# VectorE instead of GpSimd multiplies the probabilities by the reciprocal sums in every token step

## The edit

In steps 3 to 15 the two multiplications into `p_pair` move from GpSimd, where they stood at the head of the step, to VectorE, which makes them behind `weigh_experts` and ahead of `combine`, with the function that it already used from step 16 on. GpSimd's function goes.

```diff
@@ VectorE, step
                 at(3, prob_inverse)
                 at(3, prob_inverse_own)
                 at(6, weigh_experts)
-                if n >= TILES:
-                    at(3, normalise)
+                at(3, normalise)
                 at(6, combine)
                 at(6, note_token)
                 at(1, rope_products)
@@ GpSimd
-            def normalise(t):
-
-                pool.wait_ge(s["rinv_ready"], t + 1)
-                wait(pool, s["pT_ready"], t)
-                for i in range(2):
-                    G.tensor_tensor(p_pair[:, :, i], prob[:], rinv_own[:, i].unsqueeze(2).to_broadcast(
-                        [P, HEADS, SEQ]), ALU.mult).then_inc(s["p_pair_ready"], 1)
-
             def step(tile, seen, n):
                 late, now = n - STAGES, n - STAGES + 1
                 drained = n > TILES + 2
-                if tile(3) is not None and n < TILES:
-                    normalise(tile(3))
                 if 0 <= late and not drained:
                     scatter(late, 2, TOPK)
```

## What the kernel has to compute

```python
h = patches @ W.T + b
# attention on layernorm(h): q, k, v; q and k rotated
att = einsum('bhqd,bhkd->bhqk', q, k) * D ** -0.5
att = softmax(where(causal, att, -inf), axis=-1)     # exp, sum, times 1/sum
h = h + (att @ v) @ W_proj + b_proj
# feed-forward on layernorm(h): rmsnorm, gate, top 4 of 16 experts,
# swiglu in each, weighted sum of the four, plus the residual
```

## Where the time went without the edit

| | before |
|---|---|
| time, median of 3 runs | 474.62 us (474.13 to 476.05) |
| the profiled execution | 473.11 us, span 471.1 us |
| busy share of the span | PE 92%, PEld 81%, ACT 66%, DVE 63%, POOL 52% |
| busy from 60 to 100 us (token phase) | of 40.00 us: PE 37.53, DVE 34.88, ACT 30.64, POOL 29.48 |
| busy from 100 to 141 us (token phase) | of 41.00 us: PE 38.37, DVE 35.48, ACT 32.13, POOL 30.90 |
| busy from 215 to 471 us (expert phase) | of 256.00 us: PE 245.04, ACT 172.32, DVE 136.92, POOL 119.77 |

### One profiled run, no edit

How to read it: one execution, slowest core, us unless ns; L and a number is a source line. 1 busy time by engine, 2 the same in 40 slices (tenths; PEclk the granted TensorE clock), 3 DMA queues, 4 the chain that set the end, 5 groups by cost and what they waited for, 6 DMA issues and landing times.

```text
span 471.1 us, 14650 instructions
## 1 busy us (share of the span) xinstructions
PE 431.3 (92%) x3878; PEld 382.9 (81%) x3879; DVE 294.6 (63%) x1018; ACT 313.1 (66%) x816; POOL 246.2 (52%) x290
## 2 busy tenths in 40 slices
PE   5888899999999679899999999999999999999990
PEld 4666677787677467789999999999999999999990
DVE  1646889888989965855555555655555555555560
ACT  1247877887788855557667766766676677667740
POOL 3224476777677667452324445555453535443553
PEclk9989999999999955999999999999999999999996
DMA  7245367766688934254332445543343334333323
GB/s 232 98 119 150 91 182 204 191 186 191 203 223 240 258 105 126 75 116 75 56 54 47 64 64 69 73 70 57 56 70 62 55 53 73 64 39 36 35 27 33
DMA packets 41722, 49.73 MB, mean 106 GB/s; under 512 B 6387, under 2 KB 32995, under 8 KB 41668
## 3 DMA queue, kind: packets, MB, share of 16 engines
q1 hardware_dynamic: 27028, 33.93, 27.0%
q0 software_dynamic: 14640, 15.16, 19.8%
HBM read 30.83 MB, written 18.23 MB: 104 GB/s over the span
## 4 chain that ended last, share of the span: by engine, by line
PE 70%; DVE 12%; issue 7%; POOL 4%; ACT 3%; DMA 2%; POOLq 1%; DVEq 0%; ACTq 0%; SPq 0%
PE bank L567 24%; PE bank L601 15%; PE bank L577 13%; PE bank L474 4%; PE bank L552 3%; PE bank L480 2%; PE bank L499 2%; POOL routed_rows L1487 1%; PE bank L500 1%; ACT p_spread L822 1%; PE bank L543 1%; PE bank L522 1%; DMA wtok_sb<-w_tok 1%; DVE stats L1148 1%; POOL p_pair L1523 1%
## 5 line engine op out<-in xcount | busy, mean ns | idle before, releaser
L567 PE MATMUL bank<-rT,w_now 128*128 128x128 f32 x912 | 120.0, 282 | 2.0 <-ACT rT L822 2.0
L567 PEld LDWEIGHTS bank<-rT,w_now 128*128 128x128 f32 x912 | 110.7, 193 | 7.8 <-ACT rT L822 2.7
L860 ACT ACTIVATE k_spread<-bank,w_now 128x128 f32<-128x128 f32 x231 | 68.1, 372 | 57.1 <-PE bank L577 57.1
L1575 POOL DMA_INDIRECT out_rows<-x_sb,row_to x40 | 64.5, 1614 | 72.7 <-DVE x_sb L1264 32.2
L822 ACT ACTIVATE w_now<-w_sb 128x1158 f32 x77 | 89.9, 1170 | 14.1 <-ACT k_spread L860 6.5
L1241 DVE TENSOR_TENSOR v_sb<-bank,w_now 128x384 f32<-128x384 f32 x77 | 42.9, 558 | 77.4 <-PE bank L577 58.8
L601 PE MATMUL bank<-w_sb,p_spread 128*128 x474 | 84.4, 327 | 0.4 <-DVE x_sb L1264 0.3
L1487 POOL DMA_INDIRECT routed_rows<-packet,row_i x64 | 64.1, 1002 | 28.6 <-issue 14.0
L601 PEld LDWEIGHTS bank<-w_sb,p_spread 128*128 128x128 f32 x474 | 76.0, 190 | 1.3 <-issue 1.1
L1254 DVE SCALAR_TENSOR_TENSOR p_spread<-k_spread,v_sb 128x384 f32<-128x384 f32 x79 | 44.2, 560 | 33.4 <-ACT k_spread L860 29.8
L577 PE MATMUL bank<-rT,w_now 64*128 64x128 f32 x912 | 61.6, 281 | 0.0
(11 more groups left out here) (239 smaller groups left out, 652.4 us busy)
## 6 DMA issues: line engine op xcount, KB each, us to landing
x_sb<-patches SPq DMA_DIRECT2D x16, 384.0 KB, 3.5
w_sb<-w SPq DMA_DIRECT2D x32, 192.0 KB
w_sb<-w SPq DMA_DIRECT2D x16, 288.0 KB
w_sb<-w SPq DMA_DIRECT2D x64, 48.0 KB
wtok_sb<-routed_rows SPq DMA_DIRECT2D x25, 106.0 KB, 2.1
out_rows<-h SPq DMA_DIRECT2D x16, 96.0 KB
routed_rows<-zero_row SPq DMA_DIRECT2D x13, 106.0 KB
x_sb<-routed_rows SPq DMA_DIRECT2D x10, 106.0 KB, 2.4
```

Of the source, the lines that this page charges most:

```text
L567: last = mm(dst[:, c * P:(c + 1) * P], w[:, a:a + P], t[:, part, :], start=(start and c == 0), stop=(not start and c == ICH - 1))
L860: last = nc.scalar.activation(gate_act[b][:, a:a + P], ps_glu[b][:, a:a + P], ACT.Silu, bias=weights_of(j, buf)[:, GLU_B + c:GLU_B + c + 1 ...
L1575: G.indirect_dma_start(out=out, out_offset=bass.IndirectOffsetOnAxis(ap=row_to[:, b % NY:b % NY + 1].bitcast(U32), axis=0), in_=y_out[b % ...
```

## Forecast, written ahead of the run

The prediction took VectorE's order of work to close the loop of 13 token steps of about 9.5 us. Path cost about zero, gains 1.4 + 0.4 us, somewhat less where another wait takes over: about 1.5 us, so 473.1 us, within 471.0 and 475.2.

## On the chip

The kernel needs nearly the same time, 0.46% less.

| | before | after |
|---|---|---|
| time, median of 20 runs each | 474.38 us | 471.72 us |
| ratio to before | | 0.9954, interval [0.9934, 0.9975] |
| the profiled execution | 473.11 us, span 471.1 us | 470.83 us, span 468.6 us |
| busy from 60 to 100 us, of 40.00 us | PE 37.53, DVE 34.88, POOL 29.48 | PE 38.91, DVE 37.46, POOL 25.80 |
| busy from 100 to 141 us, of 41.00 us | PE 38.37, DVE 35.48, POOL 30.90 | PE 40.47, DVE 38.42, POOL 28.07 |

The kernel became faster, by 0.25 to 0.66%. In the token phase VectorE is busier than it was, and so is TensorE; GpSimd does less.

What follows compares the result with a forecast made beforehand.

Steps and rivals of the forecast that it cites:

- VectorE's order of work closes the loop of a step: Token steps, period about 9.5 us: VectorE makes `xn`, TensorE and ScalarE turn and multiply it, VectorE takes the product in `rope_c`.
- idle 0.59 us ahead of `rope_c`: After the token's note VectorE idles 0.59 us; two multiplications, about 0.54 us, fit there, so path cost is about zero.
- VectorE's transpose waited for GpSimd's multiplications in 4 steps, 1.4 us in all: Token steps: VectorE's transpose waits for GpSimd's multiplications in 4 steps; the change gains these 1.4 us.
- ScalarE's 11.2 us of waiting for the roots: Token steps: earlier GpSimd roots shrink this wait, mostly slack, worth perhaps 0.4 us in one late step.
- the GpSimd time that the prediction counted as freed: Token steps: without the two multiplications GpSimd is free 1.03 us earlier per step, so its roots come earlier.
- The slower ending that it feared: Token steps: unoverlapped multiplications cost 0.11 us, delayed `combine` 0.2 us at TensorE's turn; 13 x 0.31 = 4 us, 477.2 us; slower 0.16.

## Review

### Why the prediction was right in time, and what it had wrong about the gain

The main cause of the outcome: the change takes 0.91 us out of GpSimd's work of a step. From its first scatter to the start of `rstd`, the root for `xn`, GpSimd took 7.77 us before (110.03 to 117.80) and 6.86 after (107.83 to 114.69). That work lies in a closed chain through the three engines, which made the token step longer than the 9.17 us that VectorE and TensorE need between them. Shown by putting load back: with VectorE making the product and GpSimd doing two spare multiplications at the head of its step, where the product stood, the kernel took 476.97 us beside 475.03 us before the change, ratio 1.0056 [1.0025, 1.0088], where the change by itself gives 0.9954 [0.9934, 0.9975]. Twelve token steps, from the fourth start of `rope_c` (the rotation of queries and keys, once per step) to the sixteenth, took 113.54 us with the load and 110.03 without. The spare load was 0.19 us heavier than the old one (7.96 us for the same stretch). Without that excess the chain would still need about (19.08 - 0.19) / 2 = 9.45 us per step, an estimate from two steps of 9.54 us; before the change it needed 9.41. No run took other work from GpSimd and left it the product; that test is open.

The chain closes over two steps. TensorE's values product of one step frees GpSimd for its scatters; behind the first two of them came the product, which VectorE needs for its transpose, and behind the last two come the roots of the two normalisations, which VectorE needs for `xn` and, through ScalarE's `normed`, for `packet` just ahead of it. By either way VectorE gets to `xn` later, and TensorE starts its next pass with `xn` and ends it with a values product. Before the change, by its profile, it was the way over the transpose that closed the chain: a values product ended at 99.95 us, GpSimd's product 4.19 us later, `xn` at 109.63, and the values product of the pass behind that at 118.78. That is 18.83 us for two steps, 9.41 each. Without GpSimd's product the chain over the roots would need about (19.08 - 1.10) / 2 = 8.99 us per step, an estimate from the steps of 9.54 us with the load in place and GpSimd's 7.96 and 6.86 us.

A step takes 9.17 to 9.22 us after the change, and two limits meet there. TensorE is busy for 40.47 of 41 us, and its pass from `xn` to the end of the values product takes 9.14 us. And VectorE works 6.01 us from `rope_c` to `xn`, from where TensorE's turn and product bring the next `rope_c` 3.16 us later: 9.17 us. The second is the floor. With VectorE's product moved behind `combine`, TensorE's pass took 8.98 us and TensorE waited for `xn` in every step, and the step still took 9.16 to 9.18 us.

Point by point:

- The time, 473.1 us with a range of 471.0 to 475.2, against 471.72 measured, and the direction held. The gain was forecast as 1.5 us and came out as 2.66 us between the medians, 1.2 to 3.1 us by the interval.
- That VectorE's order of work closes the loop of a step held: that loop, from `rope_c` over `xn` and TensorE to the next `rope_c`, is the 9.17 us floor.
- That VectorE has room for the two multiplications in its idle 0.59 us ahead of `rope_c`, at no cost on the path, held for this change. They occupied VectorE for 0.54 us, took 0.41 us of that idle time, and left 0.18. Cutting them to one head of twelve gained nothing (9.17 us per step, ratio 0.9960 [0.9925, 0.9994]), nor did putting them behind `combine` (0.9964 [0.9936, 0.9992]). But the price was worked out without its condition: added to the kernel before, with GpSimd's product still in the chain, the same work cost 2.81 us between the medians (477.84 and 475.03 us, ratio 1.0080 [1.0044, 1.0115]).
- "VectorE's transpose waited for GpSimd's multiplications in 4 steps, 1.4 us in all", taken as the main gain, named the right place and a size too small. In the traces eight steps gained 2.32 us (64.66 to 140.87 us before, 63.35 to 137.24 after), and in sum the transpose started 2.01 us sooner behind `rope_s`: by 0.39 to 0.50 us in four steps, and by 0.06 to 0.08 in the four others. But ending that wait alone wins nothing. With GpSimd still making the product and the wait of the transpose taken away, by moving one scatter behind it, the time was the same: ratio 0.9996 [0.9962, 1.0029].
- That ScalarE's 11.2 us of waiting for the roots "is mostly slack", worth 0.4 us in one step, was the step that failed. When the transpose's wait went with GpSimd's work unchanged, VectorE waited for `normed` by 0.20 us in nearly every steady step, and the period was 9.53 to 9.56 us. The two waits were two ends of one chain, the second close behind the first. The change ended both because it shortened the chain; the GpSimd time that the prediction counted as freed (1.03 us, of which 0.91 show in the step) was the cause of the gain, not a by-product.
- The slower ending that it feared was that a later `combine` holds up TensorE. It does, by 0.16 us per pass (9.14 us against 8.98 with the product behind `combine`), but that cost no time, as the step is 9.17 us either way.

That the time fell into the range is in part luck: the gain was put at little more than half of what came, and the prediction did not see that the way over the roots had to become shorter too.

The profiled pair agrees with the medians only in the sum. Its spans differ by 2.5 us: 0.33 us lost ahead of the first `rope_c`, 1.41 gained in the fill (from the first `rope_c` to the fourth), 2.64 gained in the twelve steps up to the sixteenth, 1.22 lost behind that. The second comes mostly with TensorE's clock, and so may the fourth. From 28 to 30 us TensorE was busy for 1.62 us before and for 1.71 us after, both at the full clock, 2.4 GHz. Then in the kernel before it was granted half of that, 1.2 GHz, for nearly all of this stretch (stretch, its length, busy time and instructions of PE, PEld, DVE, ACT and POOL, granted clock, DMA share, GB/s):

```profile
32.00:34.00 2.00, 2.00 (x11) 2.00 (x7) 0.00 (x0) 0.00 (x0) 0.00 (x0) 0.52 0.00 0
```

After the change the clock stayed full in the same stretch:

```profile
32.00:34.00 2.00, 2.00 (x14) 1.96 (x14) 0.00 (x1) 0.00 (x0) 0.00 (x0) 1.00 0.01 4
```

Behind the token phase both kernels fell to half the clock, the kernel after between 155 and 160 us and the kernel before between 160 and 165, with TensorE waiting in part (from 155 to 160 us it was busy for 3.80 of 5 us after and 3.06 before). Both were back at the full clock for good at about the same time, 187 us, and the kernel after had a stretch at 0.81 between (170 to 175 us). The kernel after is further on by then, and does more of the expert phase ahead of that. One group of 24 matrix multiplications of the expert phase (L577) in the chain of waits before:

```profile
187.66 1.54 PE bank L577 x24
```

and the same group after, at half speed:

```profile
183.84 2.86 PE bank L577 x24
```

That the loss behind the token phase comes from the change is not shown: over the profiles of the eight kernels that were run, the time behind the sixteenth `rope_c` varies from 320.95 to 322.42 us. The fill is another matter. In the three profiles in which GpSimd makes the product it took 22.80 to 24.67 us, with a granted clock of 0.72 to 0.79 between 28 and 36 us; in the five in which VectorE makes it, 21.21 to 22.04 us at a full clock. So some of the gain may lie there. From 28 us up to the first values product, ahead of the fall, TensorE's instructions start at the same spacing to 0.1 us with and without the change, and why the clock fell in one and not in the other is open.

### What to carry to other kernels

A wait that the profile names shows where time is lost; whether ending it wins that time depends on what else hangs on the same engine. Where several waits hang on one engine's order of work, follow that engine's whole chain around the loop, over as many steps as it takes to close, and compare its length per step with the next longest loop, and not only with the busiest engine's own work: here 9.41 us against 9.17, while TensorE's own pass was 9.01. Taking work out of such a chain gains at most that difference, whichever of its waits the profile names; here, taking away one wait only uncovered the next.

### What the runs showed of the hardware

GpSimd's multiplications and some of VectorE's instructions slow each other when they fall together. With the spare multiplications at the end of GpSimd's step `xn` took 562 ns (median) against 374 in the kernel after, `packet` ahead of it 0.43 us against 0.35, and the slowest of the spare multiplications 839 ns against a median of 518. At the head of GpSimd's step, where the product stood before the change, beside `rope_c` and `rope_s`, GpSimd's multiplications took 501 to 530 ns, and `rope_c` and `rope_s` 0.56 and 0.55 us, as in the kernel after. The Trainium skill, page "SBUF — State Buffer", section "Who interferes with whom", says that a VectorE instruction with at most one input in SBUF, outside the modes that use both of its ports, does not contend with GpSimd. The traces agree for `rope_c` and `rope_s`, which have one input in PSUM. The same section of the Trainium skill says that `tensor_scalar` can run in such a mode and can then contend. `xn` is a `tensor_scalar` from SBUF and grew by 188 ns; whether it ran in such a mode no run here shows. So it matters not only how much work GpSimd has, but which VectorE instruction it stands beside.
